# A three-phase graph network: the edge layer's matmuls one group earlier, and four of 13 far masks on another engine

**Profiler page.** How to read it: one execution, slowest core, us unless ns; L and a number is a source line. 1 busy time by engine, 2 the same in 40 slices (tenths; PEclk the granted TensorE clock), 3 DMA queues, 4 the chain that set the end, 5 groups by cost and what they waited for, 6 DMA issues and landing times.

```text
span 4894.2 us, 78582 instructions
## 1 busy us (share of the span) xinstructions
PE 4398.3 (90%) x24436; PEld 3373.3 (69%) x24436; DVE 3580.9 (73%) x8638; ACT 1943.8 (40%) x2320; POOL 3609.5 (74%) x3477
## 2 busy tenths in 40 slices
PE   6988898898899998889999999999799999999996
PEld 5877787787788887756666666666466666566664
DVE  5565655565656665578888888888588888888886
ACT  1122211121211211255556565655355555555552
POOL 7777777776777777277777777777377777777774
PEclk9965655555655565599999999999899999999998
DMA  4656665554556665655556555556455555555552
GB/s 89 66 85 69 82 73 72 76 83 66 77 69 80 84 81 83 107 129 121 134 123 135 127 127 122 137 128 153 122 118 123 125 130 119 124 122 130 120 127 67
DMA packets 602850, 514.92 MB, mean 105 GB/s; under 512 B 328689, under 2 KB 511666, under 8 KB 602018
## 3 DMA queue, kind: packets, MB, share of 16 engines
q1 hardware_dynamic: 491586, 340.56, 31.3%
q0 software_dynamic: 110944, 170.63, 24.8%
HBM read 449.97 MB, written 60.89 MB: 104 GB/s over the span
## 4 chain that ended last, share of the span: by engine, by line
POOL 47%; PE 30%; issue 16%; DVE 2%; ACT 2%; another core or an unknown queue 2%; DMA 1%; POOLq 0%; SPq 0%; ACTq 0%; DVEq 0%
POOL b_ring L1417 32%; POOL b_ring L1397 9%; PE b_ps L1497 9%; PE b_ps L1508 8%; POOL b_x_ring L1427 6%; PE b_ps L1594 4%; PE b_ps L1488 2%; PE b_ps L1522 1%; PE b_ps L1472 1%; PE b_ps L1611 1%; PE b_ps L1457 1%; ACT b_hT L1823 1%; PE b_ps L1512 1%; PE b_ps L1459 1%
## 5 line engine op out<-in xcount | busy, mean ns | idle before, releaser
L1417 POOL DMA_INDIRECT b_ring<-b_m_tab,b_src_idx x1568 | 1757.2, 1121 | 624.6 <-issue 562.1
L1594 PE MATMUL b_ps<-b_a_sb,b_m_sb 128*96 128x512 bf16 x8232 | 1904.1, 384 | 96.5 <-DVE b_acc L2273 89.4
L1397 POOL DMA_INDIRECT b_ring<-x_rows,b_src_idx x1563 | 1501.0, 960 | 498.3 <-issue 468.4
L1594 PEld LDWEIGHTS b_ps<-b_a_sb,b_m_sb 128*96 128x96 bf16 x8232 | 1003.7, 125 | 802.2 <-DVE b_acc L2273 117.9
L2273 DVE TENSOR_TENSOR b_acc<-b_ps,b_acc 96x512 f32<-96x512 f32 x1316 | 899.9, 684 | 233.9 <-PE b_ps L1594 182.4
L1497 PEld LDWEIGHTS b_ps<-b_w2a_sb,b_hT 97*128 97x128 f32 x3126 | 658.3, 307 | 373.8 <-issue 254.5
L1497 PE MATMUL b_ps<-b_w2a_sb,b_hT 97*128 97x96 f32 x3126 | 726.3, 403 | 200.0 <-ACT b_hT L1823 126.9
L1874 ACT ACTIVATE b_a_sb<-b_low_in,b_minus_low 128x2048 bf16<-128x2048 bf16 (+1 forms) x364 | 690.3, 1896 | 87.6 <-PE b_ps L1594 78.4
L1508 PE MATMUL b_ps<-b_ring,b_hot 128*128 128x96 f32 x3126 | 702.1, 396 | 3.1 <-issue 2.9
L1876 ACT ACTIVATE b_a_sb<-b_a_sb,b_one_col 128x2048 bf16<-128x2048 bf16 (+1 forms) x364 | 693.0, 1904 | 11.9
L1508 PEld LDWEIGHTS b_ps<-b_ring,b_hot 128*128 128x128 f32 x3126 | 661.4, 308 | 5.0 <-issue 4.8
(11 more groups left out here) (181 smaller groups left out, 3860.1 us busy)
## 6 DMA issues: line engine op xcount, KB each, us to landing
b_low_in<-b_low_tab SPq DMA_DIRECT2D x336, 512.0 KB
b_ea_sb<-b_ea SPq DMA_DIRECT2D x112, 256.0 KB
b_ring<-b_m_tab,b_src_idx POOLq DMA_INDIRECT x1568, 3.5
b_ring<-x_rows,b_src_idx POOLq DMA_INDIRECT x1563
b_agg<-b_agg_tab SPq DMA_DIRECT2D x42, 336.0 KB
b_m_tab<-b_m_out SPq DMA_DIRECT2D x28, 504.0 KB, 3.0
b_agg_tab<-b_rows_out SPq DMA_DIRECT2D x224, 48.0 KB
b_m_tab<-b_m_sb SPq DMA_DIRECT2D x28, 336.0 KB
```

What stands on the lines that cost most here:

```text
L1397: pool.indirect_dma_start(ring[:, s, t, :], None, x_rows, bass.IndirectOffsetOnAxis(src_idx[:, s, t:t + 1], 0)).then_inc(gathered0[s][t // ...
L1417: pool.indirect_dma_start(ring[:, u, t, :], None, m_tab[ph - 1], bass.IndirectOffsetOnAxis(src_idx[:, u, t:t + 1], 0)).then_inc(gathered1[ ...
L1594: mm = nc.tensor.matmul(ps_cell[cell_bank(cell)][0:D, :].rearrange("p (s n) -> p s n", s=ND), m3_sb[:, j, part3, :], a_sb[:, g % ABUF, h, ...
```

**Timings so far.**

- time, median of 3 runs (lowest to highest): 4861.6 us (4853.56 to 4886.42)
- the profiled execution's own time, its span: 4896.0 us, 4894.2 us
- busy over the span: TensorE, VectorE, ScalarE, GpSimd: 90%, 73%, 40%, 74%
- 1400 to 2000 us (first phase): TensorE, VectorE, ScalarE, GpSimd busy, granted clock: 545.12, 350.88, 114.37, 455.29 us, 0.55
- 2100 to 2600 us (second phase): the same: 469.03, 420.59, 283.78, 391.33 us, 0.98
- near mask, L1874 and L1876, ScalarE: x364 each, 1896 and 1904 ns
- far mask, L2113, VectorE: x364, 711 ns
- gathers, L1397 and L1417, GpSimd: x1563 at 960 ns, x1568 at 1121 ns
- 2100 to 4850 us: GpSimd's idle at L1417 by issue, and for the stored table: 474.9 us in 1558 gaps, 62.5 us in one

**Computes.**

```python
# first phase (L0), N = 12500, E = 200000, D = 96, 17 edge attributes
h = relu(edge_attr @ W1.T + b1)
w = h @ W2.T + b2
agg = segment_sum(w * x[src], dst)
x = layernorm(x + relu(x @ Ws.T + bs + agg @ Wn.T + bn))
# second and third phase (L1), h = x at first, n = 1, 2
m = relu(h @ Wpn + bpn)
agg = segment_max(m[src], dst)           # 0 where a node has no edge
h = h @ Wsn + agg @ Wnn + bn             # n = 1: then relu; both: then l2norm
x = layernorm(x + h)                     # after the second layer
```

**Change tried.** In the first phase the hidden layer of the next batch is issued after group 0 of the present batch and not after group 1, save in the two batches of a turn (`K_FIRST`, `K_THIRD`) in which node matmuls stand behind group 0. The far half of chunks 2, 5, 8 and 11 of each 13 is made by ScalarE with the two activations that the near half has, and VectorE leaves it out; the counts of the semaphores follow. In the tail of the first phase ScalarE makes the second near mask after a copy, not before it.

```diff
+def far_by_scalar(g):
+    return g % CHUNKS % 3 == 2
+def far_by_vector(g):
+    return sum(1 for i in range(g + 1) if not far_by_scalar(i))
...
             def load_low(g):
                 if g >= LBUF:
                     sp.wait_ge(near_made, g - LBUF + 1)
-                    sp.wait_ge(far_made, g - LBUF + 1)
+                    sp.wait_ge(far_made, far_by_vector(g - LBUF))
...
             def body_sums(J, k):                      # TensorE
-                    if g == 1 and not last:
+                    if g == (1 if k in (K_FIRST, K_THIRD) else 0) and not last:
                         if later and k == K_FIRST:
                             pe.wait_ge(o_used, J)
...
+                        if is_int(b, 0):
+                            pe.wait_ge(h_copied, B_NG)
                         hidden(J, k + 1, b + 1)
...
             def dense(J, u, part, of=ph):             # TensorE
                         pe.wait_ge(near_made, g + 1)
-                        pe.wait_ge(far_made, g + 1)
+                        pe.wait_ge(far_made, far_by_vector(g))
...
             def near_mask(g):                         # ScalarE
+                by_far = sum(1 for i in range(g) if far_by_scalar(i))
                 nc.scalar.activation(to, low_in[:, g % LBUF, :, 0:n], ACT.Abs, bias=minus_low[:, 0:1]).then_inc(distance_ready, 1)
-                act.wait_ge(distance_ready, g + 1)
+                if far_by_scalar(g):
+                    far = a_sb[:, g % ABUF, 1, :, 0:n]
+                    nc.scalar.activation(far, low_in[:, g % LBUF, :, 0:n], ACT.Abs, bias=minus_far[:, 0:1]).then_inc(distance_ready, 1)
+                    act.wait_ge(distance_ready, g + by_far + 2)
+                    nc.scalar.activation(far, far, ACT.Relu, bias=one_col[:, 0:1], scale=-1.0)
+                else:
+                    act.wait_ge(distance_ready, g + by_far + 1)
                 nc.scalar.activation(to, to, ACT.Relu, bias=one_col[:, 0:1], scale=-1.0).then_inc(near_made, 1)
...
             def tail():                               # ScalarE
                 if ph == 0:
                     near_mask(0)
-                    near_mask(1)
...
                 sums_turned(BNC - 1)
+                if ph == 0:
+                    near_mask(1)
...
+        v.tensor_scalar(minus_far[:, :], row_f[:, :], -1.0, float(-P - 1), ALU.mult, ALU.add)
...
             def cells(J, u, part, of=ph):             # VectorE
-                    if cell == chunk_cells(g - ABUF)[-1] and g < 2 * BT * CHUNKS:
+                    if cell == chunk_cells(g - ABUF)[-1] and g < 2 * BT * CHUNKS and not far_by_scalar(g):
                         far_mask(g)
...
             def tail():                               # VectorE
                     node_second(BNC - 1)
-                    far_mask(2)
```

More of the change, by code:

```diff
@@ L935, in build_by_batch @@
     minus_low = sb("minus_low", [P, 1])
+    minus_far = sb("minus_far", [P, 1])
     one_col = sb("one_col", [P, 1])
```

**Forecast.** It took GpSimd's gathers to pace the first phase and set the later ones, with TensorE, 94% busy, limiting the gain: 4862 - 30 (hidden layer) - 45 (far masks) = 4787 us, range 4735 to 4850.

**Effect.** The kernel now needs 3.4% more time.

The kernel became slower: 5047.24 us, median of 4 runs (5033.79 to 5053.5), against 4874.01 us before (4 runs, 4853.56 to 4915.58); ratio 1.0341, 95% interval 1.0264 to 1.0417. The ratios in this document leave out executions that took over 1.5% longer than the fastest of their kernel: one of four in experiment 2 and four of 25 of the kernel before.

What follows compares the result with a forecast made beforehand.

Steps and rivals of the forecast that it cites:

- The hidden layer one group earlier is worth 30 us, 15 in GpSimd's waits and 18 in the drain.: First phase: ScalarE finishes while TensorE still has a group; about 15 us of GpSimd's slot waits, 18 of drain, together 30.
- the 60 us forecast: First phase: perhaps 60 us of TensorE's 118.6 us wait for the hidden layer's ReLU goes away.
- the two halves: First phase: about 15 us from GpSimd's slot waits, and some 18 us from a drain one batch shorter.
- VectorE's far mask lengthens the gather beside it by its own 0.74 us.: Second and third phases: a GpSimd gather beside VectorE's bf16 far mask takes 1.68 us in place of 0.94.
- Of the 83 us that four masks a turn less on VectorE would give GpSimd, 45 are kept.: Second and third phases: 112 masks bound the gain at 83 us, say 70; TensorE, 94% busy, leaves 45 us.
- ScalarE pays 426 us, which takes it from 57 to 73%, and that costs nothing in the sum.: Second and third phases: 112 masks at 3.8 us add 426 us to ScalarE, 57% to some 73%; sum subtracts only gains.
- the way to the other side: Later phases: four activations, near 8 us, delay small copies and masks; 2 us per 112 chunks, near 4925 us; slower 0.07.
- the whole 83 us of relief: Second and third phases: bound on GpSimd's gain from 112 masks leaving VectorE, subtracted in the 4925 us slower case.
- a chance of 0.07: Whole kernel: slower by over 1% was given 0.07, within 1% 0.29, faster by over 1% 0.64.

Runs made afterwards that it cites:

- experiment 2: Changed kernel with the hidden layer issued after group 1 as before, so only the far masks on ScalarE remain; ratio 1.025 (1.0126 to 1.0374) to the kernel before.

**Why the kernel became slower where I forecast faster.**

**The main cause is where ScalarE's far masks stand in its queue, not how much they are.** ScalarE works in order, and for each of these chunks it runs four activations of 2 us in a row. Two of the four chunks of a turn (8 and 11) stand right ahead of the copy of the heads. The changed kernel's timeline, start us and us (idle before and releaser in brackets):

```profile
2832.26 1.99 ACT L1888 ACTIVATE b_a_sb<-b_low_in,b_minus_low 128x2048 bf16<-128x2048 bf16 x1
2834.15 1.99 ACT L1891 ACTIVATE b_a_sb<-b_low_in,b_minus_far 128x2048 bf16<-128x2048 bf16 x1
...
2834.51 0.36 PE L1635 MATMUL b_ps<-b_held_in,b_hot_head 128*128 128x96 f32 x2
...
2834.70 2.75 PE L1607 MATMUL b_ps<-b_a_sb,b_m_sb 128*96 128x512 bf16 x12
...
2836.18 2.00 ACT L1893 ACTIVATE b_a_sb<-b_a_sb,b_one_col 128x2048 bf16<-128x2048 bf16 x1
...
2838.09 1.99 ACT L1896 ACTIVATE b_a_sb<-b_a_sb,b_one_col 128x2048 bf16<-128x2048 bf16 x1
...
2839.98 0.23 ACT L1912 ACTIVATE b_head_add<-b_ps 128x96 f32<-128x96 f32 x1
```

TensorE has the heads ready at about 2834.87 us, but ScalarE copies them only at 2839.98; TensorE runs out of matmuls at 2837.45 and idles 2.8 us until its row matmul at 2840.26. From 2300 to 3300 us TensorE's waits for ScalarE's copies of the heads and, at the turn's edge behind chunk 2, of another tile (`x_ring`) were:

```profile
PE b_ps L1614 <- ACT b_head_add L1912: 48.0, 20, 2.8
...
PE b_ps L1664 <- ACT b_x_ring L1921: 11.5, 9, 1.3
```

At 103.9 us a turn these are 5.0 and 1.2 us a turn, 6.2 of the 7.2 us by which a turn of the second phase grew. TensorE was 95% busy there before (948 of 1000 us), so a stall of it is time of the kernel.

Runs with the same number of masks on ScalarE, in another order, show it. With the masks of four other chunks there, and one small copy moved ahead of them, the kernel ran at 0.9904 of the time before (0.9868 to 0.994). With the same chunks and that copy still behind a mask it ran at 1.0077 (1.0033 to 1.0121); these two differ by order alone. With the chunks as the change has them it ran at 1.0341. Leaving those activations out altogether gave 0.991 (0.9872 to 0.9947). So ScalarE's extra work, 415 us, cost little or nothing (the ratios agree, the turns of the traces leave room for 26 us), and its place about 4% (1.0341 against 0.991, some 210 us, two ratios from different sets of runs). The change to the hidden layer is not the cause: alone it ran at 0.9955, and the masks without it at 1.025 (1.0126 to 1.0374).

GpSimd also began to wait for indices, 61.6 us from 2300 to 3300 us or 6.4 us a turn. It goes with the place of the masks too: with the four other chunks that wait was 5.8 us from 2300 to 4900 us, and 82.8 us as the change has them. GpSimd's share of the profile's chain is only 5% (47% before), so this wait is hardly on the path, but no run took it away alone.

The steps of the prediction, one by one:

- *The hidden layer one group earlier is worth 30 us, 15 in GpSimd's waits and 18 in the drain.* The sign is right and the size fits; how it divides is not shown. TensorE's wait for the ReLU fell from 118.6 to 11.5 us, more than the 60 us forecast, and in every trace with the earlier layer it was 11.4 to 12.8 us. As forecast, most of that was not time of the kernel: alone this part ran at 0.9955 (0.9914 to 0.9996), some 22 us. The trace of the changed kernel gave 27 us, the last gather 12.2 us earlier and the drain behind it (from the last gather to TensorE's last placement) 14.9 us shorter, 52.8 to 37.9 us. That the two halves came so near to the forecast is luck: in the trace of the layer moved alone GpSimd waited 24.5 us for slots and the drain was 49.7 us, and over all six traces with the earlier layer they were 6.0 to 37.2 us and 32.9 to 54.2 us.
- *VectorE's far mask lengthens the gather beside it by its own 0.74 us.* Right. Without four of its 13 masks a turn the gathers' mean fell from 1121 to 1063 ns, and the gathers need 93.7 us a turn in place of 96.6 when no engine makes those masks. The Trainium skill, page "SBUF — State Buffer", section "SBUF: two separate sides", says that GpSimd and VectorE, the latter in its two-port modes, share a pair of ports under an exclusive lock, which the one that starts first keeps for the whole instruction. The trace agrees in that the whole 0.74 us is added. It differs in who starts first: the gather that began at 3068.67 us in the kernel before, ahead of the mask at 3068.79 us, still took 1.68 us, so a gather that has begun is not yet safe.
- *Of the 83 us that four masks a turn less on VectorE would give GpSimd, 45 are kept.* Too large. With the masks left to no engine the turns were 97.0 and 94.6 us in the second and third phase, against 97.4 and 95.6 us with all masks on VectorE and the hidden layer as early: in all some 18 us. GpSimd's 96.6 us were not the only bound. TensorE was busy 947 of 1000 us there, 91.9 us of a 97.0 us turn, and in the other 5.1 us it waited mostly for VectorE's maxima (3.4 us) and for a copy by ScalarE (1.2 us). GpSimd's lead only became a longer wait for the stored table (62.5 to 102.5 us). When about 5.0 us of matmuls a turn were taken away too, the turn fell to 94.9 us and the kernel from 0.991 to 0.9786. I had noted TensorE's 94% and still counted on more than half of the gain.
- *ScalarE pays 426 us, which takes it from 57 to 73%, and that costs nothing in the sum.* This is the step that failed. The load was right (415 us in place of 426, ScalarE busy 68% from 2300 to 3300 us against 58% before), and nearly free, as the reordered kernel shows. But the sum had no term for the order, and that term was the result: 6.2 us of stalls a turn. It stood only as the way to the other side, at 2 us for each of 112 chunks and 4925 us. Its mechanism was the one that came, with stalls of 2.8 and 2.0 us at two chunks of four, and a third, smaller one at the turn's edge, about 1.5 us for each of the four. Its sum does not come out as written: 4862 - 30 + 224 - 83 is 4973 us. It also subtracts the whole 83 us of relief, most of which was not there; without that it would have been 5056 us, near the 5047.24 measured. I gave slower a chance of 0.07. The source told more: `copy_heads` stands directly behind `near_masks` of part 1, and TensorE waits for it ahead of `row`, one group of twelve matmuls after the heads.

The Trainium skill, page "Perfetto Trace Analysis", section "Optimizing Scalar/DVE Operations", advises that where ScalarE or VectorE is not saturated but makes bubbles on other engines, breaking its instructions up may let work end sooner. That bears on this case: ScalarE, 68% busy, made the bubbles. No run here broke a mask up; what was measured is that taking a copy ahead of the masks removes the bubble.

What stays open is how much of the loss belongs to each chunk, as they were moved together. It also was not tried whether the change's own four chunks, with the head copy moved ahead of them, would be as good.

**To carry to other kernels.**

When work is moved to a queue that has room, write down what stands behind it in that queue and how long each consumer can wait: 4 us more in front of a 0.25 us copy cost more than 415 us of busy time put where nothing waits. And when an engine's time is exactly the loop's period, compute the next engine's period too before crediting a gain; GpSimd needed 96.6 us a turn and TensorE's work with the waits inside it about as much, so relief of GpSimd alone showed up as a longer wait at the next barrier.

**What the runs showed of the hardware that I had not expected.**

TensorE's granted clock dropped right behind a stall of 2 us, in a stretch where TensorE was otherwise about 90% busy. In the changed kernel twelve matmuls behind the second head stall took 4.44 us where they take 2.75 us as a rule:

```profile
2861.54 0.46 PE L1614 MATMUL b_ps<-b_ident,b_pass_bc 128*96 128x128 f32 x2 [1.99 <-ACT b_head_add L1912]
2861.84 4.44 PE L1607 MATMUL b_ps<-b_a_sb,b_m_sb 128*96 128x512 bf16 x12
```

and the windows around them show the clock at half (after GpSimd's busy time: granted clock, DMA share, GB/s):

```profile
2856.00:2861.00 5.00, 3.55 (x24) 2.61 (x22) 4.45 (x11) 4.97 (x3) 3.78 (x5) 1.00 0.17 39
2861.00:2863.00 2.00, 1.46 (x7) 0.96 (x8) 0.26 (x1) 1.42 (x5) 1.70 (x2) 0.87 0.35 70
2863.00:2866.00 3.00, 3.00 (x9) 1.44 (x8) 0.69 (x1) 0.68 (x1) 2.08 (x4) 0.52 0.90 180
2866.00:2870.00 4.00, 4.00 (x35) 3.63 (x34) 3.51 (x8) 0.00 (x0) 3.08 (x4) 1.00 0.74 196
```

0.52 is about the lower level, 1.2 GHz. The 2.8 us stall at 2837 us was followed by matmuls at 1.00, so it does not come each time. From 2300 to 3300 us five of 110 such groups of twelve took 4.44 us, each behind the second head stall of every second turn; those turns took about 104.8 us and the ones between them about 103.4 us, though their second head stall was as long (1.99 us). This is about 0.9 us a turn on top of the stalls. In the same stretch none of 118 groups in the kernel before, nor of 118 in the one with the copy moved ahead, took longer than 2.8 us. That the stalls bring the drop is likely, not shown, and a stall of this length alone does not decide it.
